# Fewer filler matmuls on TensorE in a two-layer transformer kernel

### What does this kernel compute?

```python
x = _layernorm(x + _L0_attn_ref(x, ...))  # LayerNorm, 16 heads of 64, softmax over all keys, W_out, + x
x = _layernorm(x + _L0_ffn_ref(x, ...))   # base matrix, shared low-rank part, 6 routed low-rank experts
x = _layernorm(x + _L1_attn_ref(x, ...))  # latent keys and values, rotary part, causal, denom + C
x = _layernorm(x + _L1_ffn_ref(x, ...))   # 8 experts with SiLU gate, hidden size 2816, top 2
...
# both attention blocks end in the same way:
ctx = probs @ v                           # per head
out = ctx_of_all_heads @ W_out
```

### What does the change do?

The filler at each head's end goes from 14 to 6 matmuls of 512 columns, in both attention stages. The filler between the tiles of both output projections goes, with its PSUM tile.

```diff
@@ build_p1, head end (build_p3: the same, into ps_X) @@
             def em_fill(t_):
                 last = None
-                for _ in range(14):
+                for _ in range(6):
                     last = t_.matmul(ps_S[:, 0:512], ident[:, :], Pb[0][:, 0:512],
                                      start=True, stop=True)
                 return last
@@ build_p1, output projection (build_p3: the same) @@
-        ps_fil = sE.enter_context(nc.psum_tensor(pre + bb + "epsfil", [128, 128], F32)).ap()
...
             T("tensor", M("omm"), deps, em_omm)
-            if t < NTB - 1:
-                def em_efil(t_):
-                    last = None
-                    for _ in range(16):
-                        last = t_.matmul(ps_fil[:, :], ident[:, :], ident[:, :],
-                                         start=True, stop=True)
-                    return last
-                T("tensor", M("fil"), ["c2"], em_efil)
```

More of the change, by code:

```diff
@@ L1684, in build_p3 @@
             T("tensor", M("omm"), deps, em_omm)
[L1685 to L1692, removed]
             def em_res(v, i=i, j=j):
```

### Where does the old version spend its time?

How to read it: one execution, slowest core, us unless ns; L and a number is a source line. 1 busy time by engine, 2 the same in 40 slices (tenths; PEclk the granted TensorE clock), 3 DMA queues, 4 the chain that set the end, 5 groups by cost and what they waited for, 6 DMA issues and landing times. The chain is left out here.

```text
span 19332.3 us, 154400 instructions; the slowest of 8 cores (19266.8 to 19332.3 us)
## 1 busy us (share of the span) xinstructions
PE 15698.8 (81%) x56918; PEld 5440.6 (28%) x56918; DVE 5597.5 (29%) x9500; ACT 3624.3 (19%) x5110; POOL 267.2 (1%) x331
## 2 busy tenths in 40 slices
PE   5995799434688886588887699969999699959997
PEld 2111211112111111211111244424444344424443
DVE  3003200331233333233333323232223322332223
ACT  1552255112111111111111111111111111111110
POOL 0000000000000000000000000000000000000000
PEclk7556755666555556655555799979999799979998
DMA  1001000211000001100000444424443434423332
GB/s 33 0 0 53 20 0 0 57 39 51 10 0 0 0 0 53 29 0 0 0 0 12 90 72 72 72 54 81 74 75 53 93 69 72 76 63 72 72 72 54
DMA packets 303052, 797.91 MB, mean 41 GB/s; under 512 B 16248, under 2 KB 18312, under 8 KB 302064
## 3 DMA queue, kind: packets, MB, share of 16 engines
q0 software_dynamic: 251632, 603.47, 18.2%
q1 hardware_dynamic: 50688, 184.57, 2.8%
HBM read 1309.80 MB, written 67.11 MB: 71 GB/s over the span
## 5 line engine op out<-in xcount | busy, mean ns | idle before, releaser
L989 PE MATMUL p_m_psU<-p_m_zT,p_m_w1h 128*128 128x512 bf16 x11264 | 2689.4, 382 | 83.6 <-DMA p_m_w1h<-w_w 83.6
L1001 PE MATMUL p_m_psG<-p_m_zT,p_m_w3h 128*128 128x512 bf16 x11264 | 2688.5, 382 | 59.9 <-DMA p_m_w3h<-w_w 59.9
L1029 PE MATMUL p_m_psO<-p_m_w2h,p_m_Hsb 128*128 128x512 bf16 x11264 | 2489.0, 381 | 113.5 <-DVE p_acc L1042 102.2
L1013 DVE TENSOR_TENSOR p_m_Hsb<-p_m_silu,p_m_psG 128x512 bf16<-128x512 f32 x1408 | 968.1, 688 | 4075.8 <-PE p_m_psG L1001 4075.8
L1011 ACT ACTIVATE p_m_silu<-p_m_psU 128x512 f32<-128x512 f32 x1408 | 840.6, 597 | 6761.3 <-PE p_m_psU L989 6761.3
L1029 PEld LDWEIGHTS p_m_psO<-p_m_w2h,p_m_Hsb 128*128 128x128 bf16 x11264 | 1086.9, 98 | 1553.3 <-issue 323.5
L989 PEld LDWEIGHTS p_m_psU<-p_m_zT,p_m_w1h 128*128 128x128 bf16 x11264 | 1107.7, 98 | 1439.0 <-issue 163.6
L1001 PEld LDWEIGHTS p_m_psG<-p_m_zT,p_m_w3h 128*128 128x128 bf16 x11264 | 1107.2, 98 | 1410.9 <-issue 135.0
L1590 ACT ACTIVATE p_b_Pb<-p_b_psX 128x512 bf16<-128x512 f32 x1280 | 708.5, 595 | 3795.3 <-PE p_b_psX L1576 3795.3
L630 ACT ACTIVATE p_b_Pb<-p_b_psS,p_negCall 128x1024 bf16<-128x1024 f32 x1024 | 1139.6, 1113 | 980.2 <-PE p_b_psS L618 980.2
L643 PE MATMUL p_b_psctx<-p_b_Pb,p_Vb 128*65 128x512 bf16 x2048 | 1086.0, 633 | 71.3 <-DVE p_b_ctxT L598 56.1
(11 more groups left out here) (326 smaller groups left out, 10062.9 us busy)
## 6 DMA issues: line engine op xcount, KB each, us to landing
p_m_w1h<-w_w POOLq DMA_DIRECT2D x64, 2816.0 KB, 22.6
p_m_w3h<-w_w POOLq DMA_DIRECT2D x64, 2816.0 KB, 38.7
p_m_w2h<-w_w POOLq DMA_DIRECT2D x64, 2816.0 KB, 51.4
xh<-p_b_exo SPq DMA_DIRECT2D x64, 512.0 KB, 2.9
p_b_x<-xsrc SPq DMA_DIRECT2D x32, 512.0 KB, 3.5
p_b_ex<-xsrc SPq DMA_DIRECT2D x32, 512.0 KB, 4.0
p_x<-xh SPq DMA_DIRECT2D x32, 512.0 KB, 4.0
xh<-p_xo SPq DMA_DIRECT2D x32, 512.0 KB, 2.9
```

The lines of the kernel that those rows point to most:

```text
L989: last = t_.matmul(ps_U[pj][:, :], w1h[buf][:, HW * d + 128 * ht:HW * d + 128 * (ht + 1)], zT[:, 512 * d:512 * (d + 1)], start=(d == 0), s ...
L1001: last = t_.matmul(ps_G[pj][:, :], w3h[buf][:, HW * d + 128 * ht:HW * d + 128 * (ht + 1)], zT[:, 512 * d:512 * (d + 1)], start=(d == 0), s ...
L1013: lambda v, ht=ht, pj=pj: v.tensor_tensor(Hsb[:, 512 * ht:512 * (ht + 1)], silu_sb[:, :], ps_G[pj][:, :], ALU.mult))
L1029: last = t_.matmul(ps_O[u % 2][:, :], Hsb[:, 512 * ht + 128 * tl:512 * ht + 128 * (tl + 1)], w2h[buf][:, 1024 * ht + 512 * oc:1024 * ht + ...
```

### How fast was the old version?

| | us |
|---|---|
| time, median of 2 runs (19353.33 to 19408.55) | 19380.94 |
| the profiled execution's own time | 19333.84 |
| its span, slowest core | 19332.3 |
| TensorE busy (matmuls) | 15698.8 (81%) |
| VectorE busy | 5597.5 (29%) |
| ScalarE busy | 3624.3 (19%) |

### Did it help?

Change in run time: +0.49%.

The kernel after takes 19438.75 us (median of 20 runs, 19358.42 to 19625.55), the kernel before 19342.46 us (19 runs, 19290.33 to 19620.38). The ratio is 1.0049, with a 95% interval of 1.0033 to 1.0065. On 19342 us that is 95 us more, between 64 and 126 us. The ratio leaves out runs in which the cores of one die ran over 1% longer at a lower granted clock, such as the one of 19625.55 us. Behind line 685 the lines of the changed kernel that are cited here have numbers lower by one to nine.

The account below looks back on a forecast made before the run. The prediction named no bound for the whole kernel; it weighed the head ends: 64 to 96 us lost in slower broadcasts against 25 us gained leaves 40 to 70 us more, so 19,440 us, range 19,340 to 19,570 us.

Parts of the forecast that it names:

- 64 to 96 us were forecast: Head ends, both layers: a third to a half of the 64 broadcasts lose about 3 us each, 64 to 96 us.
- at most 25 us were: Head ends, both layers: with six fillers the broadcasts start earlier, giving back at most about 25 us over 64 heads.
- The filler holds the path up by under 0.4 us in a layer-0 head: Layer-0 head end: reciprocal ready at 1532.07, broadcast starts at 1532.45; the rest of the filler's 3.83 us is in ScalarE's shadow.
- The filler also raises the clock, and with six TensorE idles in front of the broadcast in layer 0, which then runs at the low level: Layer-0 head ends: a broadcast pass takes 1056 ns at the low clock against 587 ns, eight passes 3.75 us more.
- In layer 1 the gain has the same size, under 0.4 us, and the clock may rise too late or not at all: Layer-1 head ends: eight score matmuls come first, same gain; 14 fillers need 4.65 us, the clock rising after more than six.
- Taking out the fillers between the projections' tiles is worth nothing: Output projections: 16 small fillers take 1.07 us, but VectorE's next tile waits 5.17 us for its residual's DMA; no gain.
- If every broadcast ran at the low level, it would be 240 us more, 3.75 us for each: Strongest way to a clearly slower kernel: all 64 broadcasts at the low clock, 240 us, giving 19,620 us.

### Why was the prediction right, and where its parts were off?

The time was forecast at 19,440 us and measured at 19438.75, but a nearness of 1 us is luck: the forecast rose 59 us above the 19,381 known then, and the change measured 95 us (64 to 126) above 19342.46. The sum itself came out by luck too: in one core's 64 head ends the broadcasts became 134 us longer in all, where 64 to 96 us were forecast, and started 55 us earlier in all, where at most 25 us were. Each term was roughly twice its forecast, and the two errors offset each other.

The main cause is TensorE's clock in the head ends of layer 0. With 14 filler matmuls the granted clock rose during the filler and stayed at 1.00 to the end of the broadcast of the reciprocal, and the eight passes took 3.64 us. With six the clock falls back to 0.50 during the broadcast, or never rises (eight of the 32 heads of one core), and the passes take 5.90 us in the mean; the rescaling of the head and the next head's first product with V wait for them. That made the heads of layer 0 55 us longer (2305.2 to 2359.8 us, both sequences, median of the cores). With six fillers in layer 0 alone the kernel took 1.0027 of its time before and these heads 2367.1 us. Without any filler there the clock stayed at 0.50, every broadcast took 7.05 us and the heads 2406.6 us, with a ratio of 1.0047. With layer 0's fillers put back into the changed kernel these heads took 2304.9 us again, though by its slowest core that kernel was still at 1.0028 (1.0004 to 1.0051).

Why the clock falls when it does is open. In layer 0 TensorE idles in front of the broadcast with six fillers (1.23 us in the head that was read closely), but in a head end of layer 1 with six it worked without a break to the end of the broadcast, and the clock fell some 2 us into the broadcast all the same. What the two layers share is that eight fillers are gone.

The forecast's steps:

- The filler holds the path up by under 0.4 us in a layer-0 head. Right: in the mean of one core the broadcast starts 4.17 us behind the start of the filler instead of 4.40, a gain of 0.2 us, because ScalarE's reciprocal, at 3.91, is what it waits for.
- The filler also raises the clock, and with six TensorE idles in front of the broadcast in layer 0, which then runs at the low level. Right that the clock is what is lost, and the main thing; that the idling is why is not shown, as said above. The size was off: a third to a half of all broadcasts were to lose 3 us each; in layer 0 all of that core's broadcasts lost, 2.3 us in the mean.
- In layer 1 the gain has the same size, under 0.4 us, and the clock may rise too late or not at all. This is the term that was mis-sized. There the reciprocal was ready 2.7 us before the broadcast, and what stood between was filler and eight score matmuls. With eight fillers fewer the broadcast starts 5.11 instead of 6.61 us behind the start of the filler, in the mean of one core. It lasts 5.71 instead of 3.77 us, so the rescaling ends 0.2 us later a head. The stage is unchanged, 4812.2 and 4810.4 us, because two things about cancel: heads in which the clock rises became 1 us shorter (149.2 us from one filler to the next, 150.2 before), and those in which it does not, nine of 32 on that core, 2.1 us longer (152.3). With six fillers in layer 1 alone the ratio was 0.9999. The loss forecast for 64 heads came from 32.
- Taking out the fillers between the projections' tiles is worth nothing. Right: without them alone the ratio was 0.9999 (0.9984 to 1.0015). VectorE waits over 4 us for the DMA of the next residual in every tile of one core, and in the tile that was read closely the matmuls finish in that time.
- If every broadcast ran at the low level, it would be 240 us more, 3.75 us for each. In layer 0, where it was tried, it is 3.2 us a head, since the passes overlap: one takes 587 or 1056 ns, but eight take 3.64 us at the high level and 7.05 at the low one, 3.41 more, and the earlier start gives 0.2 back.

The Trainium skill, page "TensorE: Matmul & The Clock Gate", section "What's actually happening", says that the throttled state is the default and that activity releases it. The traces here agree as far as that goes: the filler brings the clock to 1.00 in every head of the kernel before, and without filler in layer 0 it stays at 0.50 in that layer's heads. But a busy engine alone is no sign of the high level here: without filler TensorE was busy for 1115 of the 1203 us of a sequence's heads, and the granted clock was 0.50 throughout.

What stays open: the heads of layer 0 explain 55 to 69 us in the two profiles of the change, and the median difference is 95 us. The interval begins at 64 us, so the larger of the two does not contradict it, but nothing shows where the other 26 to 40 us are. The stages around vary by as much from core to core in one execution (the last stage of the kernel before takes 8453.6 to 8541.4 us), and the time is that of the slowest of eight cores. The heads of layer 0 also became uneven: with the change they took 2350.8 to 2384.3 us on the eight cores, before 2304.8 to 2306.4, so that one core lost 79 us there. How much of the rest that makes is not shown.

### What carries over to other kernels?

A filler on TensorE can pay although nobody reads it: ask which instruction on the path runs behind it, and what that one costs at either clock. Here 14 fillers kept the clock high to the end of the broadcast behind them. Six did not, in layer 0 with an idle gap before the broadcast and in layer 1 without one; numbers in between were not tried. Before it is shortened, find out whether the instruction behind it waits for the filler, as in layer 1, or for another engine, as in layer 0.

### What did the runs show of the hardware?

With 14 fillers the head ends settle into a steady rhythm, and with six they do not. In the kernel before, the first head ends of core 2 differ (filler of 4.85, 4.33, 4.07, 3.97 us), and from the sixth on the heads repeat every 71.6 to 71.9 us. With no filler in layer 0 each sequence's heads take 1203.3 or 1203.4 us on every core. With six neither holds: heads whose clock rises early, late or not at all follow one another, periods go from 72.0 to 75.1 us, and the cores' stages spread from 1174 to 1195 us, where they were within 1.5 us of each other. So the kernel with six fillers is not only slower but also less even between its cores.
